# Graph thresholds of an eight-core GNN kernel: Gumbel noise handed over in block form, rows compared from wide to narrow

## The chip, the cores and the metric

The kernel runs on all eight cores of one Trainium2 chip. Each core owns 8 of the 64 batches of the output, and each builds the whole graph for itself, so the cores do not talk to each other. The metric is the device time in microseconds of the slowest core, and the median of several runs counts. TensorE is called PE here as in the profile, VectorE DVE, ScalarE ACT, GpSimd POOL, and SyncE, which issues all DMAs, SP.

## The reference

```
h   = relu(layernorm(x))                    # x: (64, 128, 1024), f32
avg = h averaged over the 64 batches        # one column of 128 per node, 1024 nodes
sim = (cosine(avg_i, avg_j) + 1) / 2        # 1024 x 1024
adj = (sim + gumbel[..., 0]) > (1 - sim + gumbel[..., 1])
nmask  = adj | adj.T | eye
common = nmask @ nmask.T
W   = adj * (adj_sym and common > 1 ? common / max(common) * common : 0)
Wn  = dinv[:, None] * W * dinv[None, :]     # dinv = column sums of W ** -0.5
y   = x + (Wn.T applied to (h @ adj_in) over the nodes) + bias
```

`gumbel` is a 1024 x 1024 x 2 f32 array, 8.4 MB. The comparison is done as cosine > gumbel1 - gumbel0; that difference is called the threshold.

## The kernel before

There are C = 8 chunks of 128 nodes; N = 1024. **Stage 1** streams all of x, 64 batches in 32 pairs, through nine slots of pairs in the tile `stream`. DVE takes the statistics (L678) and works out `rstd` and `shift` (L640 to L668) for groups of two pairs, the last two pairs being groups of their own. ACT writes relu(scale * x + shift) (L490). The sum over batches is shared: POOL adds the even batches 0 to 58 into `hsum` (L410, tile `node_sums`), PE adds the odd ones in PSUM with an identity matrix (L970), and DVE normalises the even batches 60 and 62 itself (`BY_VECTOR`, L729) and adds them (L734). DVE then adds PE's sum to `hsum` (L739).

**Stage 2** normalises the columns of `hsum`: ACT squares them (L518), PE sums over partitions (L1007), DVE and ACT form the inverse root of the eight column sums per partition (L741, L520, L709, L711, L742, L714, L722; tiles of 8 elements per partition, each waiting for the one ahead of it), PE spreads it over all partitions (`replicate`, L1014), DVE multiplies (L745).

**The thresholds.** SP issues the eight 1 MB pieces of `gumbel` (L364) behind the loads of x, into four slots (`gin`) that share memory with the stream. POOL subtracts the two planes, which lie interleaved (L418, 1024 elements per partition). Since adj.T is needed too, PE transposes threshold blocks on and above the diagonal (`turn_above`, L997) and ACT copies them from PSUM (`keep_turned`, L526).

**Stage 3**, rows of blocks i = 0 to 7, of i + 1 blocks each: PE forms the cosines of row i (L1030), DVE compares them with the threshold (L752, `adj`), with the transposed threshold (L755, `flip`), and takes the maximum of the two (L760, `nmask`); POOL sets the diagonal (L424). PE transposes both bit blocks (L1043) and ACT copies them to the upper triangle (L532, L534).

**Stage 4**, rows i = 0 to 7: PE forms `common` (L1060, bf16), ACT squares it (L546), PE transposes squares made earlier for the lower part (L1067), DVE makes the edges (L813, L774, L776) and POOL adds them up (L432). DVE counts two rows of the mask first (L794). DVE and ACT split the edges into two digits (`w_low` L789, `w_high` L559), POOL forms their sum (L442).

**Stage 5** scales `own`, the eight own batches, splits it likewise and forms 3 x 128 products of 512 columns on PE (L1148).

All engines run programs written out by hand; their order is the order of the code, and semaphores (`s_...`) tie them together. `s_above` counts POOL's subtractions, `s_scale` the inverse root, `s_unit` L745.

Of the kernel before, what the change touches and what calls it, by code (L numbers as in the profile page):

```python
# [32 lines left out]
ROUND = 2.0 ** 35  # L33


def gnn_core(nc, x, weight, bias, gumbel, out):
# [10 lines left out]
    GSLOTS = 4  # L47
# [32 lines left out]
    gum = gumbel.rearrange("(c p d) k -> c p (d k)", c=C, p=128)  # L80
# [3 lines left out]
    with ctx:  # L84
# [29 lines left out]
        xres = sb("xres", [128, XSLOTS, N])  # L114

        with nc.sbuf_tensor("stream", [128, 24 * N], FP32) as stream:
# [4 lines left out]
        GIN_PAIR = PAIRS - 9  # L123
        ABOVE_PAIR = GIN_PAIR + GSLOTS
        gin = xin[:, GIN_PAIR % XPAIRS:GIN_PAIR % XPAIRS + GSLOTS].rearrange("p s b n -> p s (b n)").rearrange(
            "p s (n k) -> p s n k", k=2)
        above = xin[:, ABOVE_PAIR % XPAIRS:ABOVE_PAIR % XPAIRS + C // 2].rearrange("p s b n -> p (s b) n")
        w_high = sb("w_high", [128, C, N], FP32R)
        w_low = sb("w_low", [128, C, N], FP32R)
        w_diff = sb("w_diff", [128, C, N], FP32R)  # L130

        with nc.sbuf_tensor("graph_tmp", [128, 6, N], FP32) as graph_tmp:
            pass
        low_edges, low_rounded = (graph_tmp[:, 2 * k:2 * k + 2, :] for k in (1, 2))
        h_digits = sb("h_digits", [128, 2, 3, N], FP32R)


        edge_sum = sb("edge_sum", [128, N])  # L140
        high_rounded = sb("high_rounded", [128, N])
# [9 lines left out]
        columns = sb("columns", [128, N])  # L151

# [14 lines left out]

        def above_bank(j):

            return bank({0: TURN_BANK, 2: DOT_BANK[0]}.get(j, 0), 2)  # L170
# [21 lines left out]
        flip = graph_tmp[:, 0:4, :].rearrange("p k n -> p (k n)").bitcast(BF16).rearrange("p (c n) -> p c n", c=C)  # L192
        turned = stream[:, 2 * XPAIRS * N:24 * N]

        def turned_blocks(k, n=1):
            return turned[:, 128 * k:128 * (k + n)]

        WIDE = C - 2  # L200
        APART = {0: WIDE * (C - 1) + 2, WIDE: WIDE * (C - 1) + 3}

        def turned_row(i):

            if i not in APART:
                return [(slice(0, 128 * (i + 1)), turned_blocks(WIDE * (i - 1), i + 1))]
            whole = [(slice(0, 128 * i), turned_blocks(WIDE * (i - 1), i))] if i else []
            return [*whole, (blk(i), turned_blocks(APART[i]))]

        def turned_column(j):  # L210

            column = turned_blocks(0, WIDE * (C - 1)).rearrange("p (c o) -> p c o", c=C - 1)
            if j == C - 1:
                return [(j, C, turned_blocks(WIDE * (C - 2) + j))]
            if j == C - 2:
                return [(j, j + 1, turned_blocks(APART[j])), (j + 1, C, turned_blocks(WIDE * (C - 2) + j))]
            if j == 0:
                return [(0, 1, turned_blocks(APART[0])), (1, C, column[:, :, blk(0)])]
            return [(j, C, column[:, j - 1:, blk(j)])]
# [11 lines left out]
        def square(i):  # L231

            start = 24 * N - 128 * (C - i) * (C - i + 1) // 2
            return stream[:, start:start + 128 * (C - i)]
# [10 lines left out]
        def rounded(i):  # L245
            k = i % ROUND_SLOTS
            return low_rounded[:, k, :] if k < 2 else high_rounded[:, :] if k == 2 else graph_tmp[:, k - 3, :]
# [13 lines left out]

        def h_count(n):

            return n + 1 - sum(k <= n for k in BY_VECTOR)

# [15 lines left out]
        s_h_vector = sem("s_h_vector")  # L281
# [14 lines left out]
        s_g = [sem(f"s_g{k}") for k in range(GSLOTS)]  # L296
# [3 lines left out]
        s_above_turned = sem("s_above_turned")  # L300
        s_turned_kept = sem("s_turned_kept")
# [6 lines left out]
        s_nm = sem("s_nm")  # L308
# [39 lines left out]
        def _(sp):  # L348
# [10 lines left out]
            for i in range(C):  # L359
                if i < GSLOTS:  # L360
                    sp.wait_ge(s_h, 2 * (GIN_PAIR + i) + 2)
                else:
                    sp.wait_ge(s_above, i - GSLOTS + 1)
                sp.dma_start(gin[:, i % GSLOTS, :, :].rearrange("p n k -> p (n k)"), gum[i, :, :]  # L364
                             ).then_inc(s_g[i % GSLOTS], 16)
# [25 lines left out]
        def _(pool):  # L391
# [21 lines left out]
            for i in range(C):  # L413
                pool.wait_ge(s_g[i % GSLOTS], 16 * (i // GSLOTS + 1))
                pool.wait_ge(s_h, h_count(2 * (ABOVE_PAIR + i // 2) + 1))
                if 2 * (ABOVE_PAIR + i // 2) in BY_VECTOR:
                    pool.wait_ge(s_h_vector, 1)
# [4 lines left out]
            for i in range(C):  # L422
                pool.wait_ge(s_both, i + 1)
                pool.affine_select(out=nmask[:, i, blk(i)], in_=nmask[:, i, blk(i)], compare_op=ALU.not_equal, fill=1.0,  # L424
                                   base=0, pattern=[[-1, 128]], channel_multiplier=1).then_inc(s_nm, 1)
# [10 lines left out]
            def difference(i):  # L436
                if i == UNDER_SQUARES:

                    pool.wait_ge(s_edge, C + 1)
# [32 lines left out]
        def _(act):  # L472
# [28 lines left out]
            for t, pairs in enumerate(GROUPS):  # L501
                for p in pairs:
                    for b in range(2):
                        if 2 * p + b not in BY_VECTOR:
                            relu(p, b)
# [16 lines left out]
            def keep_turned(j):  # L522
                act.wait_ge(s_above_turned, j + 1)
                for i0, i1, place in turned_column(j):
                    from_bank = above_bank(j)[:, 128 * (i0 - j):128 * (i1 - j)]
                    last = act.activation(place, by_chunk(from_bank) if i1 - i0 > 1 else from_bank, ACT.Copy)  # L526
                last.then_inc(s_turned_kept, 1)

            def upper(i):

                act.wait_ge(s_both_turned, i)
                act.activation(nmask[:, 0:i, blk(i)], by_chunk(turn_bank(0)[:, 0:128 * i]), ACT.Copy).then_inc(s_upper, 1)  # L532
                act.wait_ge(s_flip_turned, i)
# [3 lines left out]
            for j in range(C):  # L537
                keep_turned(j)
                if j >= 3:
                    upper(j - 2)  # L540
            upper(C - 2)
            upper(C - 1)

# [4 lines left out]
            def round_edges(i):  # L548

                act.wait_ge(s_edge, i + 1)  # L550
                if i >= ROUND_SLOTS:
                    act.wait_ge(s_low, i - ROUND_SLOTS + 1)
# [639 lines left out]
```

## Time and profile before

| | us |
|---|---|
| median of 3 runs | 306.7 |
| all three | 305.36, 306.7, 309.96 |
| span of the profiled execution, slowest core | 304.2 |
| spans of the eight cores | 302.2 to 304.2 |

The time of the profiled execution outside its span is not listed by itself; the median stands 2.5 us over the span. A row of the timeline has the start, the duration, the engine, the line, the operation, and output and input by tile; successive instructions of one kind are put together with their count, and a bracket gives the idle time ahead of the row and what ended it. PEclk is the granted TensorE clock, where 1.00 is 2.4 GHz and 0.50 is 1.2 GHz.

### The profile page before, as it was taken

To read this page: it belongs to the slowest core of one execution; us is meant where nothing else is said; L and a number is where in the kernel's file an instruction comes from. 1 tells how busy PE (TensorE), PEld (TensorE's weight loads), DVE (VectorE), ACT (ScalarE), POOL (GpSimd) and SP (SyncE) were. 2 spreads that over 40 slices of the span, in tenths; PEclk is the share of its full clock that TensorE was granted. 3 is DMA by queue.
4 is the path that set the end of the run, shared out by engine and by line. 5 is a ranking of instruction groups with operands and counts; after the bars stand their busy time and mean duration, and the time that the engine had idled before them with its cause. 6 is when DMAs were issued, how large, how long until landed. Compare 5 with 4: busy or idle time off the path is not lost.

```text
span 304.2 us, 3961 instructions; the slowest of 8 cores (302.2 to 304.2 us)
## 1 busy us (share of the span) xinstructions
PE 233.6 (77%) x993; PEld 157.6 (52%) x997; DVE 247.7 (81%) x436; ACT 147.2 (48%) x178; POOL 184.4 (61%) x106
## 2 busy tenths in 40 slices
PE   0009688888886658288999737997899999999992
PEld 0003244554442113185665425885587787787882
DVE  1589899999999998936977999699968768767845
ACT  1037777898997777041666871322313224214310
POOL 2007777667777669972102789339386966966651
PEclk9999999999999999859999975589599999999998
DMA  6799999999999997970000000001411313313411
GB/s 170 260 323 343 333 339 323 311 344 335 338 335 314 328 314 276 310 241 0 2 0 2 2 0 2 0 1 40 166 61 46 103 71 103 103 71 103 127 46 70
DMA packets 14277, 50.64 MB, mean 166 GB/s; under 512 B 1712, under 2 KB 2096, under 8 KB 13232
## 3 DMA queue, kind: packets, MB, share of 16 engines
q1 hardware_dynamic: 14256, 50.40, 50.5%
q8 instruction: 8, 0.13, 0.2%
q14 instruction: 13, 0.11, 0.1%
HBM read 46.20 MB, written 4.19 MB: 166 GB/s over the span
## 4 chain that ended last, share of the span: by engine, by line
PE 35%; DMA 25%; DVE 17%; issue 13%; ACT 5%; SPq 3%; DVEq 0%; ACTq 0%
DMA stream<-x 25%; PE ps L1148 24%; SPq L354 2%; DVE w_low L789 2%; PE ps L1109 2%; ACT stream L490 2%; PE ps L1060 2%; PE ps L1030 2%; DVE node_sums L734 2%; DVE shift L668 2%; PE ps L997 1%; DVE graph_tmp L776 1%; PE ps L1007 1%; DVE xres L776 1%; DVE h_digits L849 1%
## 5 line engine op out<-in xcount | busy, mean ns | idle before, releaser
L678 DVE BATCH_NORM_STATS2 stats<-stream 128x6 f32<-128x512 f32 x128 | 83.4, 674 | 13.1 <-DMA stream<-x 12.6
L410 POOL TENSOR_TENSOR node_sums<-node_sums,stream 128x1024 f32<-128x1024 f32 x26 | 61.3, 2359 | 23.4 <-ACT stream L490 21.5
L490 ACT ACTIVATE stream<-stream,shift,rstd 128x1024 f32<-128x1024 f32 (+1 forms) x55 | 64.3, 1215 | 15.0 <-DVE shift L668 15.0
L970 PE MATMUL ps<-stream,ident 128*128 128x512 f32 x112 | 54.3, 609 | 19.8 <-ACT stream L490 19.8
L970 PEld LDWEIGHTS ps<-stream,ident 128*128 128x128 f32 x112 | 19.1, 189 | 49.8 <-issue 49.8
L464 POOL TENSOR_TENSOR total<-total,columns 128x512 f32<-128x512 f32 x15 | 22.7, 1513 | 24.1 <-DVE total L923 24.1
L1148 PE MATMUL ps<-w_diff,h_digits 128*128 128x512 f32 x128 | 34.6, 416 | 2.9 <-DVE h_digits L849 2.9
L1148 PE MATMUL ps<-w_high,h_digits 128*128 128x512 f32 x128 | 31.5, 390 | 0.0
L1148 PE MATMUL ps<-w_low,h_digits 128*128 128x512 f32 x120 | 30.5, 396 | 0.4 <-DVE h_digits L845 0.2
L1148 PEld LDWEIGHTS ps<-w_diff,h_digits 128*128 128x128 f32 x128 | 25.6, 201 | 9.4 <-issue 4.0
L970 PE MATMUL ps<-own,ident 128*128 128x512 f32 x16 | 10.3, 792 | 24.0 <-ACT own L490 24.0
L1148 PEld LDWEIGHTS ps<-w_high,h_digits 128*128 128x128 f32 x128 | 24.0, 188 | 5.2
L468 POOL TENSOR_TENSOR xres<-total,xres 128x512 f32<-128x512 f32 x15 | 24.7, 1646 | 3.1 <-POOL total L464 3.1
L587 ACT ACTIVATE h_digits<-cut_h 128x1024 fp32r<-128x1024 f32 (+1 forms) x11 | 9.0, 825 | 35.5 <-DVE cut_h L841 35.5
L1148 PEld LDWEIGHTS ps<-w_low,h_digits 128*128 128x128 f32 x120 | 21.9, 188 | 7.6 <-issue 3.3
L442 POOL TENSOR_TENSOR w_diff<-w_high,w_low 128x1024 fp32r<-128x1024 f32 x7 | 18.5, 2657 | 10.5 <-DVE w_low L789 10.5
L920 DVE TENSOR_TENSOR first<-first,ps 128x512 f32<-128x512 f32 x15 | 10.2, 681 | 17.5 <-PE ps L1148 14.5
L410 POOL TENSOR_TENSOR node_sums<-node_sums,own 128x1024 f32<-128x1024 f32 x4 | 9.4, 2359 | 21.0 <-ACT own L490 20.7
L849 DVE SCALAR_TENSOR_TENSOR h_digits<-cut_h,h_digits 128x1024 fp32r<-128x1024 f32 (+1 forms) x9 | 20.0, 2233 | 0.7
L616 ACT ACTIVATE first<-ps 128x512 f32<-128x512 f32 x16 | 9.4, 593 | 22.5 <-PE ps L1148 22.5
L1060 PE MATMUL ps<-graph_bits 128*128 128x512 bf16 (+3 forms) x93 | 16.7, 324 | 3.7 <-DVE node L813 2.1
L970 PEld LDWEIGHTS ps<-own,ident 128*128 128x128 f32 x16 | 3.8, 257 | 29.7 <-issue 29.7
(117 smaller groups left out, 407.7 us busy)
## 6 DMA issues: line engine op xcount, KB each, us to landing
stream<-x SPq DMA_DIRECT2D x64, 512.0 KB, 15.4
stream<-gumbel SPq DMA_DIRECT2D x8, 1024.0 KB, 11.3
xres<-x SPq DMA_DIRECT2D x8, 512.0 KB, 4.8
out<-xres SPq DMA_DIRECT2D x15, 256.0 KB, 2.0
out<-xres SPq DMA_DIRECT2D x2, 128.0 KB, 1.9
w_sb<-weight SPq DMA_DIRECT2D x1, 64.0 KB, 8.3
bias_sb<-bias SPq DMA_DIRECT2D x1, 0.5 KB, 9.6
```

What stands on the lines that cost most here:

```text
L410: pool.tensor_tensor(hsum[:, :], hsum[:, :], h_of(p, 0), ALU.add).then_inc(s_pool_sum, 1)
L442: pool.tensor_tensor(w_diff[:, i, :], w_high[:, i, :].bitcast(FP32), w_low[:, i, :].bitcast(FP32), ALU.add).then_inc(s_diff, 1)
L464: pool.tensor_tensor(total[:, g % 2, :], total[:, g % 2, :], columns[:, half(f)], ALU.mult).then_inc(s_weighted, 1)
L468: pool.tensor_tensor(xres[:, n % XSLOTS, half(f)], total[:, g % 2, :], xres[:, n % XSLOTS, half(f)], ALU.add).then_inc(s_y, 1)
L490: act.activation(h_of(p, b)[:, cols], xin[:, p % XPAIRS, b, cols], ACT.Relu, bias=shift[:, n:n + 1], scale=rstd[:, n:n + 1]).then_inc(s_h, 1)
L616: act.activation(first[:, g % 2, :], ps[:, PRODUCT_BANKS[g % 2][0], :], ACT.Copy, scale=BASE + 1.0).then_inc(s_first, 1)
L678: return dve.bn_stats(stats[:, t % 2, c // 2, 6 * f:6 * f + 6], xin[:, p % XPAIRS, b, half(f)])
L849: dve.scalar_tensor_tensor(out=h_digits[:, n % 2, 2, cols], in0=cut_h[:, n % 2, cols], scalar=1.0 / BASE, in1=h_digits[:, n % 2, 1, cols]. ...
L920: dve.tensor_tensor(first[:, g % 2, :], first[:, g % 2, :], ps[:, diff, :], ALU.subtract).then_inc(s_second, 1)
L970: return pe.matmul(ps[:, f, :], ident[:, :], h_of(p, 1)[:, half(f)], start=p == 0, stop=True, skip_group_check=True)
L1060: return pe.matmul(common_bank(i)[:, cols], nmask[:, k, blk(i)], nmask[:, k, cols], start=k == 0, stop=k == C - 1)
L1148: last = pe.matmul(ps[:, PRODUCT_BANKS[g % 2][k], :], h_digits[:, n % 2, which, blk(c)], w_digit[:, c, half(g % 2)], start=c == 0, stop=c ...
```

## The change

1. The host hands `gumbel` over in two arrays: `diagonals` (the eight diagonal blocks, 1 MB) and `edges`, which for each row of blocks i = 7 to 1 holds the i blocks left of the diagonal and, transposed on the host, the i blocks above it, so that nothing but the diagonal blocks is transposed on the chip.
2. They go to a tile `thresholds` of their own, so the 14 DMAs for `edges` wait for no slot. POOL subtracts the planes of `diagonals` in two instructions of 512 elements, masks the diagonal in two more (`affine_select`, fill -3e38, which sets the diagonal of `nmask`; L424 goes), and subtracts the planes of each row in one instruction of 256 i elements, i = 7 to 1.
3. PE transposes only the eight masked diagonal blocks (`turn_diagonals`), after `replicate`.
4. Stage 3 runs from i = 7 to 0. `common` of row 0 is accumulated during it (`common_first`); the parts of rows 1 and 2 that were formed early are now formed in stage 4.
5. ACT normalises batches 60 and 62. POOL adds batch 60, PE adds batch 62. L729 and L734 go.
6. The rounding buffers get a slot for each row, so the waits on `ROUND_SLOTS` and `UNDER_SQUARES` go.

```diff
-    BY_VECTOR = (B - 4, B - 2)
-    ROUND_SLOTS = 5
-    UNDER_SQUARES = C - (C + 2) // 2
...
+        with nc.sbuf_tensor("thresholds", [128, C // 2, 4 * N], FP32) as thresholds:
+            pass
+        with nc.sbuf_tensor("rounds", [128, C, N], FP32) as rounds:
+            pass
...
+        def threshold_pairs(i):
+            m, at = (C - 1 - i, 0) if i >= LINES else (i, 2 * (2 * (C - 1 - i) + 1))
+            sides = thresholds[:, m, 128 * at:128 * (at + 2 * (2 * i + 1))].rearrange("p (s r) -> p s r", s=2)
+            return sides[:, :, 0:128 * i], sides[:, :, 128 * (i + 1):128 * (2 * i + 1)]
...
-                sp.dma_start(gin[:, i % GSLOTS, :, :].rearrange("p n k -> p (n k)"), gum[i, :, :]
-                             ).then_inc(s_g[i % GSLOTS], 16)
+            sp.wait_ge(s_h, 2 * DIAGONAL_PAIR + 2)
+            sp.dma_start(d_in.rearrange("p k c o -> p (k c o)"), diagonals).then_inc(s_d_in, 16)
+            for i in range(C - 1, 0, -1):
+                for place, source in zip(threshold_pairs(i), edge_sources(i)):
+                    sp.dma_start(place, source).then_inc(s_g[i], 16)
...
-            for p in range(PAIRS - 2):
+            for p in range(PAIRS - 1):
                 pool.wait_ge(s_h, 2 * p + 1)
...
-                pool.tensor_tensor(above[:, i, :], gin[:, i % GSLOTS, :, 1], gin[:, i % GSLOTS, :, 0], ALU.subtract
-                                   ).then_inc(s_above, 1)
+            pool.wait_ge(s_d_in, 16)
+            for k, upper in enumerate((True, False)):
+                rows = slice(LINES * k, LINES * (k + 1))
+                pool.tensor_tensor(diagonal_slots(upper, 0), d_in[:, 1, rows, :], d_in[:, 0, rows, :], ALU.subtract
+                                   ).then_inc(s_d_above, 1)
+            for k, upper in enumerate((True, False)):
+                pool.wait_ge(s_d_above, k + 1)
+                pool.affine_select(out=d_masked[:, LINES * k:LINES * (k + 1), :], in_=diagonal_slots(upper, 0),
+                                   compare_op=ALU.not_equal, fill=BELOW, base=0, pattern=[[0, LINES], [-1, 128]],
+                                   channel_multiplier=1).then_inc(s_d_masked, 1)
+            for i in range(C - 1, 0, -1):
+                ones_plane, zeros_plane = threshold_pairs(i)
+                pool.wait_ge(s_g[i], 32)
+                pool.tensor_tensor(ones_plane, ones_plane, zeros_plane, ALU.subtract).then_inc(s_above, 1)
...
-            for n in BY_VECTOR:
-                dve.tensor_scalar(h_of(n // 2, 0), xin[:, n // 2 % XPAIRS, 0, :], rstd[:, n:n + 1], shift[:, n:n + 1],
-                                  ALU.mult, ALU.add).then_inc(s_h_vector, 1)
-                bump(dve.scalar_tensor_tensor(out=hsum[:, :], in0=h_of(n // 2, 0), scalar=0.0, in1=hsum[:, :],
-                                              op0=ALU.max, op1=ALU.add))
+            dve.wait_ge(s_pool_sum, PAIRS - 1)
...
+            for f in range(2):
+                add(PAIRS - 1, f, 0)
...
+            replicate(6, 1)
+            turn_diagonals(0)
+            turn_diagonals(1)
+            cosines(C - 1)
+            cosines(C - 2)
...
+            for i in range(C - 3, -1, -1):
+                cosines(i)
+                if i + 3 < C:
+                    common_first(i + 3)
+                turn(i + 2)
+            common_first(2)
+            turn(1)
+            common_first(1)
+            last = common_first(0)
```

On POOL, from the last additions to `hsum` to the first of the edges. Before:

```order
14 L410 TENSOR_TENSOR node_sums<-node_sums,stream 128x1024 x26
15 L418 TENSOR_TENSOR stream<-stream 128x1024 x8
16 L424 AFFINE_SELECT graph_bits<-graph_bits 128x128 x8
17 L432 TENSOR_TENSOR edge_sum<-graph_tmp 128x1024
```

The same place on POOL after the change:

```order
14 L409 TENSOR_TENSOR node_sums<-node_sums,stream 128x1024 x27
15 L415 TENSOR_TENSOR thresholds<-stream 128x4x128 x2
16 L419 AFFINE_SELECT xres<-thresholds 128x512 x2
17 L425 TENSOR_TENSOR thresholds<-thresholds 128x2x896
18 L425 TENSOR_TENSOR thresholds<-thresholds 128x2x768
19 L425 TENSOR_TENSOR thresholds<-thresholds 128x2x640
20 L425 TENSOR_TENSOR thresholds<-thresholds 128x2x512
21 L425 TENSOR_TENSOR thresholds<-thresholds 128x2x384
22 L425 TENSOR_TENSOR thresholds<-thresholds 128x2x256
23 L425 TENSOR_TENSOR thresholds<-thresholds 128x2x128
```

One addition of `hsum` has come ahead of the subtractions, the eight equal subtractions have become two small and seven of falling width, and the masking stands ahead of the wide ones.

On PE, from the last additions of batches to the first transposed bits. Before:

```order
18 L970 MATMUL ps<-stream,ident 128x512 x24
19 L997 MATMUL ps<-ident,stream 128x128 x8
20 L1007 MATMUL ps<-ones,node_sums 128x1 x8
21 L997 MATMUL ps<-ident,stream 128x128 x13
22 L1014 MATMUL ps<-ident,node 128x128 x8
23 L1030 MATMUL ps<-node_sums 128x128
24 L1030 MATMUL ps<-node_sums 128x256
```

The same place on PE after the change (L942 is the former L970, L970 the former L1007, L977 the former L1014, L998 the former L1030):

```order
18 L942 MATMUL ps<-stream,ident 128x512 x26
19 L970 MATMUL ps<-ones,node_sums 128x1 x8
20 L977 MATMUL ps<-ident,node 128x128 x8
21 L987 MATMUL ps<-ident,xres 128x128 x8
22 L998 MATMUL ps<-node_sums 128x512 x3
23 L998 MATMUL ps<-node_sums 128x384
24 L998 MATMUL ps<-node_sums 128x512
```

Two additions have come in, the 21 transposes of thresholds around L1007 have gone, eight of diagonal blocks stand between `replicate` and the first cosines, and the first cosines are those of the widest row. A matmul of two f32 operands counts once here and twice in the profile.

On DVE, around the inverse root. Before:

```order
195 L739 TENSOR_TENSOR node_sums<-ps,node_sums 128x512 x2
196 L741 TENSOR_SCALAR node<-ps 128x8
197 L709 RECIPROCAL node<-node 128x8
198 L711 TENSOR_TENSOR node<-node 128x8
199 L742 TENSOR_SCALAR node<-node 128x8
200 L714 SCALAR_TENSOR_TENSOR node<-node 128x8
201 L722 SCALAR_TENSOR_TENSOR node<-node 128x8
202 L745 TENSOR_TENSOR node_sums<-ps,node_sums 128x512 x2
203 L752 TENSOR_TENSOR graph_bits<-ps,stream 128x128
```

The same place on DVE after the change:

```order
195 L695 RECIPROCAL node<-node 128x8
196 L697 TENSOR_TENSOR node<-node 128x8
197 L718 TENSOR_SCALAR node<-node 128x8
198 L700 SCALAR_TENSOR_TENSOR node<-node 128x8
199 L708 SCALAR_TENSOR_TENSOR node<-node 128x8
200 L721 TENSOR_TENSOR node_sums<-ps,node_sums 128x512 x2
201 L728 TENSOR_TENSOR graph_bits<-ps,thresholds 128x1024
```

The chain of small instructions is the same under other line numbers; the first comparison behind it is 1024 wide, where it was 128.

## Rows read from the trace of the kernel before

**Rows 1.** The page: engines' busy time, and the chain that ended last.

```profile
span 304.2 us, 3961 instructions; the slowest of 8 cores (302.2 to 304.2 us)
PE 233.6 (77%) x993; PEld 157.6 (52%) x997; DVE 247.7 (81%) x436; ACT 147.2 (48%) x178; POOL 184.4 (61%) x106
PE 35%; DMA 25%; DVE 17%; issue 13%; ACT 5%; SPq 3%; DVEq 0%; ACTq 0%
```

**Rows 2.** Timeline, the end of the sum over batches.

```profile
112.74 4.86 POOL L410 TENSOR_TENSOR node_sums<-node_sums,stream 128x1024 f32<-128x1024 f32 x2 [1.62 <-ACT stream L490]
114.00 8.77 PE L970 MATMUL ps<-stream,ident 128*128 128x512 f32 x16 [2.25 <-ACT stream L490]
...
115.09 2.36 ACT L490 ACTIVATE stream<-stream,shift,rstd 128x1024 f32<-128x1024 f32 x2
...
117.54 4.76 DVE L729 TENSOR_SCALAR stream<-stream,rstd,shift 128x1024 f32<-128x1024 f32 x2
117.55 9.33 POOL L418 TENSOR_TENSOR stream<-stream 128x1024 f32<-128x1024 f32 x4
...
125.30 2.66 DVE L734 SCALAR_TENSOR_TENSOR node_sums<-stream,node_sums 128x1024 f32<-128x1024 f32 x1 [0.17 <-DVE node_sums L734]
...
128.14 1.29 DVE L739 TENSOR_TENSOR node_sums<-ps,node_sums 128x512 f32<-128x512 f32 x2 [0.17 <-DVE node_sums L734]
```

**Rows 3.** Timeline, the inverse root and the first comparisons.

```profile
129.69 3.55 PE L1007 MATMUL ps<-ones,node_sums 128*128 128x1 f32 x16 [6.05 <-ACT node_sums L518]
...
133.01 1.89 POOL L418 TENSOR_TENSOR stream<-stream 128x1024 f32<-128x1024 f32 x1 [1.44 <-DMA stream<-gumbel]
133.10 3.01 PE L997 MATMUL ps<-ident,stream 128*128 128x128 f32 x13
133.35 0.17 DVE L741 TENSOR_SCALAR node<-ps 128x8 f32<-128x8 f32 x1 [3.93 <-PE ps L1007]
...
134.23 0.70 DVE L711 TENSOR_TENSOR node<-node 128x8 f32<-128x8 f32 x1
134.85 0.16 DVE L742 TENSOR_SCALAR node<-node 128x8 f32<-128x8 f32 x1
...
135.38 0.17 DVE L722 SCALAR_TENSOR_TENSOR node<-node 128x8 f32<-128x8 f32 x1
...
135.91 2.87 PE L1014 MATMUL ps<-ident,node 128*128 128x128 f32 x16
...
138.89 0.69 DVE L745 TENSOR_TENSOR node_sums<-ps,node_sums 128x512 f32<-128x512 f32 x1 [0.27 <-PE ps L1014]
...
140.30 0.29 DVE L752 TENSOR_TENSOR graph_bits<-ps,stream 128x128 bf16<-128x128 f32 x1 [0.71 <-PE ps L1030]
```

**Rows 4.** Timeline, a small DVE instruction beside a running addition of POOL.

```profile
179.02 3.15 POOL L432 TENSOR_TENSOR edge_sum<-edge_sum,graph_tmp 128x1024 f32<-128x1024 f32 x1 [0.62 <-ACT w_high L559]
...
179.94 2.25 DVE L804 TENSOR_SCALAR node<-node 128x8 f32<-128x8 f32 x1
```

**Rows 5.** PE's windows: us, busy time, granted clock, DMA share, GB/s.

```profile
117.00:117.50 0.50, 0.50 (x2) 0.64 0.82 344
...
137.00:138.00 1.00, 1.00 (x7) 0.58 0.00 0
...
199.00:200.00 1.00, 1.00 (x5) 0.86 0.00 0
```

**Rows 6.** Timeline, the end of the comparisons and the start of the edges.

```profile
149.67 1.96 PE L1030 MATMUL ps<-node_sums 128*128 128x512 f32 x4
...
155.34 0.69 DVE L760 TENSOR_TENSOR graph_bits<-graph_bits,graph_tmp 128x1024 bf16<-128x1024 bf16 x1
...
156.99 4.87 PE L1060 MATMUL ps<-graph_bits 128*128 128x512 bf16 x26
...
157.94 2.29 DVE L794 TENSOR_REDUCE node<-graph_bits 128x2 f32<-128x2048 bf16 x1 [1.91 <-ACT graph_bits L532]
...
161.35 0.29 DVE L813 TENSOR_REDUCE node<-ps 128x1 f32<-128x128 f32 x1 [1.12 <-ACT stream L546]
...
168.95 0.28 DVE L813 TENSOR_REDUCE node<-ps 128x1 f32<-128x128 f32 x1
```

**Rows 7.** Groups by shape: POOL masks one diagonal block.

```profile
L424 POOL TENSOR_SCALAR_AFFINE_SELECT graph_bits<-graph_bits 128x128 bf16<-128x128 bf16 x8 | 2.3, 292 | 15.9 <-DVE graph_bits L760 15.9
```

**Rows 8.** Timeline, PE around the second inverse root.

```profile
190.01 3.54 PE L1109 MATMUL ps<-ones,edge_sum 128*128 128x1 f32 x16
...
193.42 7.10 PE L967 MATMUL ps<-w_high,ones_r 128*128 128x512 f32 x18
```

More of the change, by code:

```diff
@@ L33, with gnn_core @@
 ROUND = 2.0 ** 35
-def gnn_core(nc, x, weight, bias, gumbel, out):
+BELOW = -3.0e38
+def gnn_core(nc, x, weight, bias, diagonals, edges_in, out):
     B, T, N = x.shape
@@ L210, in turned_column @@
[L210 to L219, printed above, removed]
+        LINES = C // 2
@@ new lines, in edge_sources, with diagonal_slots @@
+        def edge_sources(i):
+            size, start = 128 * 2 * 128 * i, 128 * 4 * 128 * (C * (C - 1) - i * (i + 1)) // 2
+            return [edges_in[start + k * size:start + (k + 1) * size].rearrange("(p s n) -> p s n", p=128, s=2)
+                    for k in range(2)]
+        def diagonal_slots(upper, side):
+            flat, line = thresholds[:, :, :].rearrange("p m n -> p (m n)"), 4 * C
+            if upper:
+                start, step = (C - 1) * (1 + 2 * side) + side, line - 1 - 2 * side
+            else:
+                start, step = 2 * (2 * (C - 1) + 1) + side, line - 3 + 2 * side
+            before = max(0, start + LINES * step - LINES * line)
+            window = flat[:, 128 * (start - before):128 * (start - before + LINES * step)]
+            return window.rearrange("p (m r) -> p m r", m=LINES)[:, :, 128 * before:128 * (before + 1)]
@@ L231, in square @@
         def square(i):
-            start = 24 * N - 128 * (C - i) * (C - i + 1) // 2
-            return stream[:, start:start + 128 * (C - i)]
+            start = 128 * (C * (C + 1) - (C - i) * (C - i + 1)) // 2
+            return squares[:, start:start + 128 * (C - i)]
         def common_bank(i):
@@ L295, in gnn_core @@
         s_unit = sem("s_unit")
-        s_g = [sem(f"s_g{k}") for k in range(GSLOTS)]
+        s_d_in = sem("s_d_in")
+        s_d_above = sem("s_d_above")
+        s_d_masked = sem("s_d_masked")
+        s_d_turned = sem("s_d_turned")
+        s_d_kept = sem("s_d_kept")
+        s_g = [sem(f"s_g{k}") for k in range(C)]
         s_above = sem("s_above")
@@ L967, in keep_warm, with add @@
                     pe.matmul(ps[:, bank_, :], lhs, rhs, start=True, stop=True)
[L969 to L970 removed]
+            def add(p, f, b=1):
+                return pe.matmul(ps[:, f, :], ident[:, :], h_of(p, b)[:, half(f)], start=p == 0, stop=True,
                                  skip_group_check=True)
             for p in range(PAIRS - 1):
[L974 removed]
+                pe.wait_ge(s_h, 2 * p + 2)
                 add(p, 0)
@@ L1060, in common, with common_first @@
                 return pe.matmul(common_bank(i)[:, cols], nmask[:, k, blk(i)], nmask[:, k, cols],
-                                 start=k == 0, stop=k == C - 1)
+                                 start=k == C - 1, stop=k == 0)
+            def common_first(k):
+                pe.wait_ge(s_upper, C - 1 - k)
+                pe.wait_ge(s_both, C - k)
+                for f in range(2):
+                    last = common(0, f, k)
+                return last
             def turn_squares(j):
@@ L1094, in _ @@
                 for f in range(2):
-                    if HALF * (f + 1) > 128 * i and (i >= 3 or f == 1):
-                        for k in range(C):
+                    if i and HALF * (f + 1) > 128 * i:
+                        for k in range(C - 1, -1, -1):
                             last = common(i, f, k)
```

216 lines of the change are left out of this document (73 added, 143 removed).

## The prediction

> **What bounds the kernel now.** I read the page first. No engine is the bound by itself: DVE is busy 81% of the span and PE 77%, and the chain that ended last is spread over PE, DMA, DVE and idle time [rows 1]. So the kernel is a row of stages with one hand-over after another, and I went through the timeline stage by stage. All that the change touches lies between 112 and 187 us; the 117 us behind that are stage 5, in which nothing is altered but line numbers, and the statistics ahead of it are the same too.
>
> In that stretch the path is: DVE's two normalisations and two additions (117.54 to 127.96), then the sum of the halves at 128.14 [rows 2]; ACT's squares, column sums on PE (129.69, 3.55 us), the small DVE chain from 133.35 to 135.55, PE's `replicate` until 138.78, the last multiplication until 139.58, and the first comparison at 140.30 [rows 3]; comparisons until 156.03, then a turn of the widest row, DVE's count and the first edge work at 161.35 [rows 6]. POOL's subtractions lie beside it.
>
> **The change part by part.** I work against this execution, whose span is 304.2 us; the median of 306.7 stands 2.5 us above it, and I add what comes out to the median.
>
> *Sum over batches.* DVE's 10.4 us go. What is late next is PE: its 16 additions run without a gap from 114.00 to 122.77 [rows 2]. Four more (batch 62) cost 0.43 us each at the high clock, a figure near the 8.77 / 16 = 0.55 of the row, which has its first 3.2 us at the low clock [rows 2, 5]. So PE ends at 124.5, its first half at 123.7. ACT's two more relus of 1.18 us end batch 62 at 119.8 and the last half at about 121.4, and POOL's addition of batch 60 runs from 117.6 to 119.95: both ahead of PE. The sum of the halves starts at 123.8 instead of 128.14: **4.3 us earlier**.
>
> *Column sums.* They start at 125.3, 0.8 us after PE's last addition, so I take the high clock for them; the 3.55 us of before followed six idle microseconds. At half the time they end at about 127.2, with 3.5 us as the other end. The chain's first instruction that has both inputs in SBUF (L711) is asked for 0.9 us later, as before: at 128.2.
>
> *Small chain against POOL.* Here is the step that decides. An 8-element instruction of DVE takes 0.16 us (L742, L722). But L711, the same size, took 0.70 us and ended at 134.93 just as POOL's subtraction (133.01 + 1.89) ended at 134.90 [rows 3]. L804, also 8 elements, took 2.25 us and ended at 182.19, POOL's addition at 182.17 [rows 4]. L729, begun at 117.54, needed 4.76 us for two, and during it POOL's instructions came in turn with DVE's [rows 2]. So such an instruction waits until the running POOL instruction ends, and POOL, if it has more work, comes in again ahead of DVE's next. Before, POOL was starved by DMA there (1.44 us idle ahead of 133.01 [rows 3]) and the chain met one short rest of an instruction. The Trainium skill, "SBUF — State Buffer", section "🔬 SBUF: two separate sides", says the port pair of the two is an exclusive lock held for a whole instruction; by that rule, too, the length of POOL's instruction is what counts, and the rows agree (2.25 us for 8 elements).
>
> After the change POOL has no hole. It ends `hsum` at 119.95, and by then the data are near: DMA moved 344 GB/s until it ran out of slots [rows 5], and now all 8.4 MB are asked for in a row, so I estimate the last of it by 131 us and each row ahead of POOL's turn. POOL's additions of 1024 elements take 2.36 us (half of 4.86 for two, less overlap) [rows 2], so 2.3 ns an element. Two diagonal subtractions of 512: 2.36, until 122.3. Two maskings of 512 elements: one block of 128 takes 0.29 [rows 7], so between 0.6 and 2.3 us for both; I take 2.0, until 124.3. Then row 7, 1792 elements, 4.1 us, until 128.4; row 6, 3.5 us; row 5, 2.95; row 4, 2.36; row 3, 1.8.
> L711, asked for at 128.2, runs at 128.4 to 128.6. POOL takes row 6, until 132.1; L742 runs until 132.3. POOL takes row 5, until 135.2; L714 runs until 135.4. POOL takes row 4, until 137.75; L722 until 137.9. The inverse root stands at 137.9 instead of 135.55: **2.4 us later**, though it began 5 us earlier. Bounds: with the 1.89 us of the interleaved subtraction [rows 3] as the rate and cheap maskings, the four waits end at 134.75 (0.8 us earlier than before). With column sums of 3.5 us the chain begins one POOL instruction later and ends behind row 3 at 139.5 (4.0 later). I take the middle, since the contiguous additions are the nearest row.
>
> *Up to the first comparison.* From the inverse root to the end of the multiplication were 4.03 us [rows 3], at the low clock; PE has now idled for 10 us, so the same: 141.95. `replicate` ends at 141.15, then eight transposes at 0.23 us (3.01 / 13 [rows 3]): 143.0, 1.05 us behind the multiplication. The cosines of row 7 are 1.96 us at the high clock [rows 6] and up to 3.9 at the low. Once busy, PE got the high clock back after 3.2 us in one place and after 8 us in another (114.00 to 117.2, 129.69 to 137.8 [rows 2, 3, 5]); it would fall in the middle of these cosines, so 2.8 us. First comparison at about 145.95 instead of 140.30: **5.65 us later**.
>
> *Comparisons.* The 24 DVE instructions are the same in shapes but for one split less: 15.7 us. Before, from the first comparison to the first edge work were 21.05 us, as the widest row came last: 1.9 idle, 2.29 for the count, 1.1 idle [rows 6]. Now the last turn is one block (ACT's copy of 128 elements about 0.3 us), and `common` of row 0 is done: 16.1 + 2.29 = 18.4, **2.65 us less**. POOL's subtractions end at about 141.5, ahead of them, so no wait is added there; the comparisons read PSUM anyway.
>
> *Edges.* Row 1 needs all its 16 products, row 2 too. At 4.87 / 26 = 0.19 us each [rows 6] (0.22 for 512 columns) PE needs 3.1 + 2.7 + 2.3 us for rows 1 to 3 and 1.2 for their transposes. That brings ACT's square of row 3 to 27 us after the first comparison, where DVE's own work would have it at 18.4 + 7.6 = 26.0 (168.95 - 161.35 [rows 6]): **1.0 us given back**. From there the order is as before.
>
> *The dropped slot waits* cost nothing: L554 for row 5 and L442 for row 3 were let go by other work. The masking on POOL of 0.29 us a row lay beside longer DVE work.
>
> Sum: +5.65 - 2.65 + 1.0 = +4.0, so **310.7 us**. A measurement here tells about 2% from no change, that is 300.6 to 312.8.
>
> **The rivals.**
> *A, faster: the chain does not meet POOL.* If POOL's long instructions wait for data, or let a small DVE instruction in, the root stands at 128.9. `replicate` then ends at 131.0 to 132.1, first comparison at 134.1 (high clock) to 137.4 (low). Against 140.30 that is -6.2 to -2.9, with -1.65 from the rest: 298.9 to 302.2. For it: the comparison side is faster in every other term, and no row has a POOL instruction of over 1024 elements. Against: each row above shows a wait to the very end of POOL's instruction, and DMA is ahead.
> *B, in between: DVE gets two instructions per turn.* L742 follows L711 with no wait; if it slips in too, one turn of 2.4 to 3.5 us goes: 303 to 307.
> *C, slower by over 2%: the clock stays low into the comparisons.* After 190.01 PE ran nearly without a gap and was at the high clock only in 199 to 200 [rows 5, 8]. If it rises later than 9 us after 138, the cosines of row 7 cost 3.9 (+1.1), those of row 6 just miss DVE (+0.3) and those of row 5 with the turn of row 7 behind them cost about 1.5 us more: 313.6. It decides from a rise after about 147 us.
>
> **How the numbers follow.** Main case 0.60, 307 to 312.8. A 0.20, of it a bit over half under 300.6. B 0.10. C 0.10. Faster by over 2%: 0.15; slower by over 2%: 0.11; within: 0.74. The range of 301.5 to 313.0 takes in the main case, B and the edges of A and C, some 0.8. Since cases of both signs are in it, the likeliest one's own range is 307 to 312.8.
>
> **What would show it.** The sum of the halves at 123 to 125. DVE's L697, L718, L700 and L708 at 2 to 4 us each, each ending with a POOL row of L425; that is the test, for if they take 0.2 us it is rival A. The first comparison (L728) at 144 to 148, the first L785 18 to 19 us behind it, and PE's L1022 without a gap after the comparisons. It would be wrong if POOL's wide rows ran at another rate than 2.3 ns, or if L425 had an idle time ended by DMA.

## The result and the profile after

The changed kernel takes 309.13 us (median of 4 runs, 308.74 to 310.24), the kernel before 306.37 us (4 runs, 305.36 to 309.96). The ratio is 1.0094 with a 95% interval of 1.0059 to 1.013: slower by 0.9% (2.8 us between the medians), clear of noise and well inside 2%. Ratios, here and in the table of the experiments, are formed from executions within 1.5% of the fastest one of their kernel; three of the four of e3_pieces lie above that, so it has none. The spans of the eight cores in the profiled execution are 305.4 to 307.1 us, that of the slowest core is 307.1 against 304.2 before.

The timeline of the changed kernel from the last column of the sum over batches to the first comparison, in the order of the prediction's steps:

```profile
118.33 5.39 PE L942 MATMUL ps<-stream,ident 128*128 128x512 f32 x12 [0.31 <-ACT stream L487]
119.65 2.50 POOL L415 TENSOR_TENSOR thresholds<-stream 128x512 f32<-128x512 f32 x2
122.10 1.23 POOL L419 TENSOR_SCALAR_AFFINE_SELECT xres<-thresholds 128x512 f32<-128x512 f32 x2
122.96 0.69 DVE L715 TENSOR_TENSOR node_sums<-ps,node_sums 128x512 f32<-128x512 f32 x1 [5.75 <-PE ps L942]
123.29 16.14 POOL L425 TENSOR_TENSOR thresholds<-thresholds 128x1792 f32<-128x1792 f32 x7
...
124.52 1.92 PE L970 MATMUL ps<-ones,node_sums 128*128 128x1 f32 x16 [0.81 <-ACT node_sums L514]
...
127.12 0.20 DVE L695 RECIPROCAL node<-node 128x8 f32<-128x8 f32 x1 [0.40 <-ACT node L516]
127.42 3.24 DVE L697 TENSOR_TENSOR node<-node 128x8 f32<-128x8 f32 x1
130.59 2.92 DVE L718 TENSOR_SCALAR node<-node 128x8 f32<-128x8 f32 x1
133.60 2.19 DVE L700 SCALAR_TENSOR_TENSOR node<-node 128x8 f32<-128x8 f32 x1
135.90 1.65 DVE L708 SCALAR_TENSOR_TENSOR node<-node 128x8 f32<-128x8 f32 x1
137.70 3.75 PE L977 MATMUL ps<-ident,node 128*128 128x128 f32 x16 [11.26 <-DVE node L708]
...
145.34 1.23 DVE L728 TENSOR_TENSOR graph_bits<-ps,thresholds 128x1024 bf16<-128x1024 f32 x1 [3.09 <-PE ps L998]
```

Beside [rows 2] and [rows 3]: the sum over batches is taken up at 122.96 instead of 128.14, and the column sums take 1.92 us instead of 3.55. Then four instructions on 8 elements take 3.24, 2.92, 2.19 and 1.65 us, where before their kin took 0.70, 0.16, 0.17 and 0.17. These are POOL's rows 6, 5, 4 and 3 on the same core, each read in a short window of its own:

```profile
127.22 3.42 POOL L425 TENSOR_TENSOR thresholds<-thresholds 128x1536 f32<-128x1536 f32 x1
130.59 2.88 POOL L425 TENSOR_TENSOR thresholds<-thresholds 128x1280 f32<-128x1280 f32 x1
133.43 2.35 POOL L425 TENSOR_TENSOR thresholds<-thresholds 128x1024 f32<-128x1024 f32 x1
135.72 1.81 POOL L425 TENSOR_TENSOR thresholds<-thresholds 128x768 f32<-128x768 f32 x1
```

They end at 130.64, 133.47, 135.78 and 137.53, and the four DVE instructions at 130.66, 133.51, 135.79 and 137.55. Each POOL row starts where the one ahead of it ends, so no data were missing. The other cores show the same four durations within 0.02 us, but for one first wait of 2.83 us, on core 6. There the first instruction was asked for later in row 6, and it ended with that row all the same:

```profile
127.14 3.42 POOL L425 TENSOR_TENSOR thresholds<-thresholds 128x1536 f32<-128x1536 f32 x1
...
127.45 0.20 DVE L695 RECIPROCAL node<-node 128x8 f32<-128x8 f32 x1 [0.40 <-ACT node L516]
127.76 2.83 DVE L697 TENSOR_TENSOR node<-node 128x8 f32<-128x8 f32 x1
```

The reciprocal (L695), which has one input, took 0.20 us in the middle of this POOL row. One input is not what frees an instruction, however: L718 has one too, and took 2.92 us.

And the end of the comparisons with the start of the edges, to hold against [rows 6]:

```profile
161.99 2.29 DVE L766 TENSOR_REDUCE node<-graph_bits 128x2 f32<-128x2048 bf16 x1 [1.40 <-ACT graph_bits L525]
...
164.20 0.28 DVE L785 TENSOR_REDUCE node<-ps 128x1 f32<-128x128 f32 x1
...
166.99 0.29 DVE L785 TENSOR_REDUCE node<-ps 128x1 f32<-128x128 f32 x1 [1.38 <-ACT graph_tmp L535]
...
169.70 0.29 DVE L785 TENSOR_REDUCE node<-ps 128x1 f32<-128x128 f32 x1 [1.22 <-ACT graph_tmp L535]
...
172.85 0.28 DVE L785 TENSOR_REDUCE node<-ps 128x1 f32<-128x128 f32 x1
```

The first comparison is 5.0 us later than before, the first edge work 2.85 us later, row 3 of the edges 3.9 us later, and it stays 3.9 later to the last edge (L794 at 190.94; the same instruction before, L822, at 187.04).

### The profile page after: what moved, and what is told of

The parts are those of the page before. It is cut to its first block, busy times and chain, and to the rows that moved or that the text cites. A ratio compares the mean times of both kernels' runs of the same rounds, so it can differ in the third digit from the quotient of the medians.

```text
span 307.1 us, 3865 instructions; the slowest of 8 cores (305.4 to 307.1 us)
## 1 busy us (share of the span) xinstructions
PE 232.6 (76%) x973; PEld 153.9 (50%) x973; DVE 246.0 (80%) x431; ACT 145.8 (47%) x172; POOL 186.4 (61%) x102
## 4 chain that ended last, share of the span: by engine, by line
PE 43%; DVE 19%; DMA 13%; issue 11%; ACT 10%; SPq 2%; DVEq 0%; ACTq 0%
PE ps L1112 24%; DMA stream<-x 13%; ACT stream L487 7%; PE ps L942 6%; PE ps L956 4%; DVE w_low L762 3%; PE ps L1073 2%; PE ps L1022 2%; DVE thresholds L731 2%; DVE graph_bits L728 1%; DVE shift L654 1%; DVE graph_tmp L751 1%; PE ps L977 1%; SPq L355 1%; DVE node L697 1%
## 5 line engine op out<-in xcount | busy, mean ns | idle before, releaser
L409 POOL TENSOR_TENSOR node_sums<-node_sums,stream 128x1024 f32<-128x1024 f32 x27 | 63.7, 2361 | 23.5 <-ACT stream L487 21.5
L487 ACT ACTIVATE stream<-stream,shift,rstd 128x1024 f32<-128x1024 f32 (+1 forms) x57 | 66.4, 1215 | 14.8 <-DVE shift L654 14.8
L942 PE MATMUL ps<-stream,ident 128*128 128x512 f32 x116 | 56.2, 610 | 20.2 <-ACT stream L487 20.2
L942 PEld LDWEIGHTS ps<-stream,ident 128*128 128x128 f32 x116 | 19.8, 189 | 51.5 <-issue 51.5
L942 PE MATMUL ps<-own,ident 128*128 128x512 f32 x16 | 10.3, 789 | 22.8 <-ACT own L487 22.8
L432 POOL TENSOR_TENSOR graph_tmp<-graph_tmp 128x1024 f32<-128x1024 f32 x2 | 5.5, 2752 | 29.8 <-DVE graph_tmp L751 29.8
L1022 PE MATMUL ps<-graph_bits 128*128 128x512 bf16 (+3 forms) x96 | 17.8, 325 | 2.2 <-DVE node L785 2.2
## 6 DMA issues: line engine op xcount, KB each, us to landing
thresholds<-edges SPq DMA_DIRECT2D x2, 896.0 KB, 18.4
```

The lines of the kernel that those rows point to most:

```text
L487: act.activation(h_of(p, b)[:, cols], xin[:, p % XPAIRS, b, cols], ACT.Relu, bias=shift[:, n:n + 1], scale=rstd[:, n:n + 1]).then_inc(s_h, 1)
L942: return pe.matmul(ps[:, f, :], ident[:, :], h_of(p, b)[:, half(f)], start=p == 0, stop=True, skip_group_check=True)
L1022: return pe.matmul(common_bank(i)[:, cols], nmask[:, k, blk(i)], nmask[:, k, cols], start=k == C - 1, stop=k == 0)
```

## The experiments

The theory (1): the root's small DVE instructions each wait for the end of a long POOL instruction. The rival (2): the loss lies in the wide rows first, the transposes of the diagonal and PE's clock. All runs below come with runs of the kernel before on the same chip, and ratios are to those.

| run | median us | ratio to before, 95% |
|---|---|---|
| e1_held | 301.23 | 0.9834 (0.9805 to 0.9863) |
| e2_held_early | 301.35 | 0.9846 (0.9821 to 0.9871) |
| e3_pieces | 313.76 (306.39 to 314.2) | none |
| e4_batches | 302.93 | 0.9894 (0.9864 to 0.9924) |
| e5_pieces_apart | 301.39 | 0.9834 (0.9787 to 0.9881) |
| e6_held_warm | 299.22 | 0.9774 (0.9731 to 0.9816) |
| e7_held_early_warm | 299.61 | 0.9774 (0.9733 to 0.9815) |
| e8_all | 298.07 | 0.9722 (0.97 to 0.9744) |

**e1_held: POOL's rows 6 to 1 wait for the root.**

```diff
                 pool.wait_ge(s_g[i], 32)
+                if i == C - 2:
+                    pool.wait_ge(s_scale, 1)
```

> The changed kernel, with one wait more: POOL takes row 6 and the narrower ones only when the first inverse root stands (s_scale), row 7 as before. Theory 1 (the four small DVE instructions of the root each wait for the end of a long POOL instruction): row 7 ended at 127.27 and the chain's first such instruction is asked for at 127.42, so the four take 0.2 us each, the root stands at about 128.3 instead of 137.55, and the first comparison is at 133.6 (high clock of PE) to 137 (low). The subtractions then run beside the first comparisons and may cost one to three microseconds there, at the maxima (L735, both inputs in SBUF). 298 to 302 us. Theory 2 (the loss is in the wide rows coming first, the diagonal transposes and PE's low clock, and POOL only happens to run there): within 1 us of 309.1.

```profile
127.80 0.20 DVE L697 RECIPROCAL node<-node 128x8 f32<-128x8 f32 x1 [0.40 <-ACT node L518]
128.10 0.17 DVE L699 TENSOR_TENSOR node<-node 128x8 f32<-128x8 f32 x1
128.19 0.17 DVE L720 TENSOR_SCALAR node<-node 128x8 f32<-128x8 f32 x1
128.46 0.17 DVE L702 SCALAR_TENSOR_TENSOR node<-node 128x8 f32<-128x8 f32 x1
128.73 0.17 DVE L710 SCALAR_TENSOR_TENSOR node<-node 128x8 f32<-128x8 f32 x1
129.04 12.72 POOL L427 TENSOR_TENSOR thresholds<-thresholds 128x1536 f32<-128x1536 f32 x6 [1.09 <-DVE node L710]
129.04 3.75 PE L979 MATMUL ps<-ident,node 128*128 128x128 f32 x16 [1.93 <-DVE node L710]
...
136.75 1.23 DVE L730 TENSOR_TENSOR graph_bits<-ps,thresholds 128x1024 bf16<-128x1024 f32 x1 [3.16 <-PE ps L1000]
```

One wait more, and the kernel is 7.9 us faster than the changed one (309.13 to 301.23) and 1.7% faster than the kernel before. All four instructions take 0.17 us, and the root stands at 128.90 instead of 137.55. The wide rows still come first here, the transposes still stand behind `replicate`, and `replicate` still takes 3.75 us: theory 2 is out as the cause of the slowdown. The first comparison came at the slow end of what was expected, since PE's clock was low: from the root to it are 7.85 us on this core and 6.5 to 7.4 on the others. The maximum of the first row (L737, both inputs in SBUF) now runs beside POOL's held rows: it took 0.73 us on this core and 1.17 to 2.08 on the others.

**e3_pieces: the same subtractions in 28 instructions of 256 elements.**

```diff
-                pool.tensor_tensor(ones_plane, ones_plane, zeros_plane, ALU.subtract).then_inc(s_above, 1)
+                for k in range(i):
+                    last = pool.tensor_tensor(ones_plane[:, :, blk(k)], ones_plane[:, :, blk(k)],
+                                              zeros_plane[:, :, blk(k)], ALU.subtract)
+                last.then_inc(s_above, 1)
```

> The changed kernel, POOL's seven subtractions cut into 28 of 256 elements, in the same place and order and of the same sum. Theory 1 (a DVE instruction waits for the end of the one POOL instruction that runs): each of the four waits falls to at most 0.75 us, the root stands at about 130.4 instead of 137.55; PE's clock is low by then: 302 to 304 us. Theory 3 (POOL's load as such slows DVE down, however it is cut): 309 us or a little more, as POOL is busy for at least as long.

In the root it went as theory 1 has it on seven cores of the profiled execution, and not on the eighth. Two timelines of the same execution, first core 0 of the seven, then the slowest:

```profile
122.56 19.15 POOL L426 TENSOR_TENSOR thresholds<-thresholds 128x256 f32<-128x256 f32 x28
...
126.68 0.72 DVE L700 TENSOR_TENSOR node<-node 128x8 f32<-128x8 f32 x1
...
138.49 3.77 DVE L738 TENSOR_TENSOR graph_bits<-graph_bits,thresholds 128x1024 bf16<-128x1024 bf16 x1
```

```profile
123.31 19.09 POOL L426 TENSOR_TENSOR thresholds<-thresholds 128x256 f32<-128x256 f32 x28
...
127.78 14.64 DVE L700 TENSOR_TENSOR node<-node 128x8 f32<-128x8 f32 x1
142.35 0.16 DVE L721 TENSOR_SCALAR node<-node 128x8 f32<-128x8 f32 x1
```

The seven cores have spans of 301.7 to 305.4 us, the eighth has 311.7. Its first small instruction waited until 142.42, and POOL's last piece ended at 142.40: not the one that was running but all that were left, 22 pieces of 0.71 us. Its granted clock, 0.923, lies among those of the others (0.922 to 0.929), so the clock is not the reason. In three of four executions one or two cores, not always the same, stood 8 to 10 us over the middle of the others, so the median is 313.76; only one of these executions was profiled.

The seven cores met the same thing later. Their first maximum, L738, has both inputs in SBUF and takes 0.69 us in the changed kernel (L735), where POOL is done by then. Here it took 2.72 to 3.77 us, and on each of them it ended 0.55 us after the very last of POOL's pieces (on core 0 at 142.26, the last piece at 141.71), so four or five pieces went ahead of it. That is one reason why even the fourth execution, at 306.39, lies above my 302 to 304.

So the wait does shorten with the piece: the small instructions took 0.2 to 0.8 us on seven cores, which theory 3 doesn't allow. But "to the end of the POOL instruction that runs" is not the whole rule. Where the pieces follow each other without a wait, DVE may get its turn after one piece or only after all that are left, and what decides between the two is not shown. My price for this kernel missed for that reason.

**e5_pieces_apart: each piece waits for the end of the one before** (the diff shows what the loop of e3 gains, without the new semaphore and its counter).

```diff
+                    if k < i - 1:
+                        pieces[0] += 1
+                        last.then_inc(s_piece, 1)
+                        pool.wait_ge(s_piece, pieces[0])
+                    else:
+                        last.then_inc(s_above, 1)
+                        pool.wait_ge(s_above, C - i)
```

> The cut subtractions again (28 of 256 elements, run e3), but POOL waits for the end of each before it issues the next. In e3 the small DVE instructions took 0.2 to 0.8 us on seven cores, and on one core the first of them took 14.64 us, to the end of POOL's whole row of 28. Theory 4: DVE can lose the turn for good where POOL's instructions follow without a wait between them; with the wait no core shows a DVE instruction over 1 us, all cores lie within some 3 us, and the time is 303 to 305 us, stable. Rival: the wait changes nothing, since what decides is only how many instructions POOL has, and most runs are again at 313 us.

The spans of all cores in all four executions are 296.8 to 299.6 us, the four times 301.12 to 301.49, 1.6 us under my range. The small instructions of its slowest core:

```profile
129.22 0.52 DVE L708 TENSOR_TENSOR node<-node 128x8 f32<-128x8 f32 x1
129.66 0.16 DVE L729 TENSOR_SCALAR node<-node 128x8 f32<-128x8 f32 x1
129.92 0.68 DVE L711 SCALAR_TENSOR_TENSOR node<-node 128x8 f32<-128x8 f32 x1
130.71 0.17 DVE L719 SCALAR_TENSOR_TENSOR node<-node 128x8 f32<-128x8 f32 x1
```

With a hole of 0.2 us between POOL's instructions no core is left waiting, and two of the four find it free; on no core does one of the four take over 0.68 us, or the first maximum over 1.05. POOL has as much work as in the changed kernel and is at it during the whole root (on this core from 124.66 to 149.99); only the length of one instruction and the holes are different. So POOL's load as such is not what slows the root. The length alone (e3) shortens the waits in the root on most cores, and the holes are needed to make that hold on all.

**e4_batches: the kernel before with part 5 alone** (batches 60 and 62 on ACT, POOL and PE).

```diff
-    BY_VECTOR = (B - 4, B - 2)
+    BY_VECTOR = ()
...
-            for p in range(PAIRS - 2):
+            for p in range(PAIRS - 1):
...
+            pe.wait_ge(s_h, B - 1)
+            for f in range(2):
+                add(PAIRS - 1, f, 0)
```

> The kernel before with part 5 of the change alone: ACT normalises batches 60 and 62, POOL adds 60, PE adds 62, DVE's L729 and L734 go. By my working the sum of the halves starts 4.3 us earlier (123.8). POOL's subtractions start 2.4 us later, and four of them run until 127.5, after which it waits for data, so that the root meets little of them. 302 to 304 us. Rival: the later subtractions hold up the transposed thresholds and so the comparisons, and all is given back: 306 us.

```profile
124.08 0.69 DVE L739 TENSOR_TENSOR node_sums<-ps,node_sums 128x512 f32<-128x512 f32 x1 [6.15 <-PE ps L970]
...
128.56 1.92 POOL L418 TENSOR_TENSOR stream<-stream 128x1024 f32<-128x1024 f32 x1 [0.75 <-DMA stream<-gumbel]
128.63 1.87 DVE L742 TENSOR_SCALAR node<-node 128x8 f32<-128x8 f32 x1
...
136.07 0.29 DVE L752 TENSOR_TENSOR graph_bits<-ps,stream 128x128 bf16<-128x128 f32 x1 [1.02 <-PE ps L1033]
...
138.38 1.89 POOL L418 TENSOR_TENSOR stream<-stream 128x1024 f32<-128x1024 f32 x1 [0.76 <-DMA stream<-gumbel]
138.48 1.95 DVE L760 TENSOR_TENSOR graph_bits<-graph_bits,graph_tmp 128x256 bf16<-128x256 bf16 x1
```

1.1% faster than before. The sum starts at 124.08, 4.1 us earlier, and the first comparison 4.2 us earlier. One of the root's small instructions met a subtraction here too: L742 took 1.87 us and ended at 130.50, POOL's at 130.48. The edges start at 159.15, only 2.2 us earlier, as the comparisons now meet POOL's last subtractions (L760 at 138.48, 1.95 us). So part 5 brings 3 us by itself, and the other parts together, as they were made, turn that into a loss of 2.8. With POOL held (e1) those other parts bring 1.7 us over e4, 300.33 to 301.64 against 302.64 to 303.4 on the same chip.

**e2_held_early: e1, and the diagonal transposes ahead of `replicate`** (diff against e1).

```diff
-            replicate(6, 1)
             turn_diagonals(0)
             turn_diagonals(1)
+            replicate(6, 1)
```

> As the run before, and PE transposes the masked diagonal blocks ahead of replicate, in the idle time in which the root is worked out. Theory 1: the transposes leave the path between replicate and the cosines (1.0 us), and PE's idle time ahead of replicate falls from 2 us to about 1, so that it keeps the high clock: 297 to 300 us, 0.5 to 3 us under the run before. Rival: the transposes were hidden behind the multiplication of DVE, and the time is that of the run before.

No gain: 301.35. The transposes did leave the path, but on the slowest core PE's clock was low for longer. Windows of PE on the slowest core of e2, then of e1 (us, busy, granted clock, DMA share, GB/s):

```profile
127.60:128.00 0.40, 0.40 (x5) 0.70 1.11 284
...
135.00:136.00 1.00, 1.00 (x3) 0.50 0.00 0
```

```profile
135.00:136.00 1.00, 1.00 (x3) 0.88 0.00 0
```

In e2 the clock fell at about 127.8, in the middle of the transposes (0.70 in the window), in e1 at about 128.4 (0.70 in 128 to 129), while PE was idle. Ahead of it PE had done only the column sums, in e2 the first transposes too, since its last 512-column addition ended (124.4 in e1, 124.5 in e2). In e1 the clock rose soon after 135, in e2, with a pause of 0.94 us ahead of the cosines, only at about 138 (0.75 in 137 to 139). From the root to the first comparison are 8.7 us on two cores of e2, this one among them, and 5.7 to 6.9 on the other six, where e1 has 6.5 to 7.9. Most cores gained, but the slowest one sets the time, and it didn't.

**e6_held_warm and e7_held_early_warm: matmuls that nobody reads in PE's pauses.** The first is e1 with one ahead of the column sums and two behind them, the second e2 with one ahead of the sums and one behind the transposes (each f32, 512 columns). The diff shows what e6 has over e1.

```diff
+            pe.wait_ge(s_kept, OWN)
+            keep_warm(4, ident[:, :], own[:, 0, half(0)], 1)
             for j in range(C):
...
             last.then_inc(s_col, 1)
+            keep_warm(0, ident[:, :], own[:, 0, half(0)], 2)
```

> Run e1 (rows 6 to 1 of POOL held until the root stands) with three f32 matmuls of 512 columns that nobody reads on PE: one ahead of the column sums and two behind them, in the time in which PE waits. In e1 PE's granted clock fell at about 128.3, and replicate (3.75 us against 1.95 at the high clock), the transposes and half of the first cosines ran at the low one; the first comparison was at 136.75. If real work in the gap keeps the clock: first comparison at 133 to 134, 297.5 to 299 us. Rival: the clock falls all the same, 301.2 us or a little above.

> Run e2 (held, and diagonal transposes ahead of replicate) with one idle f32 matmul of 512 columns ahead of the column sums and one behind the transposes. If the clock is kept: the transposes are off the path too, first comparison at 132.5 to 133.5, 297 to 298.5 us. If the clock falls all the same: 301.3 us, as e2, whose cosines of the first row took 5.5 us for both rows at the low clock.

```profile
130.16 2.02 PE L981 MATMUL ps<-ident,node 128*128 128x128 f32 x16
...
135.19 1.23 DVE L730 TENSOR_TENSOR graph_bits<-ps,thresholds 128x1024 bf16<-128x1024 f32 x1 [2.21 <-PE ps L1002]
...
137.65 1.65 DVE L737 TENSOR_TENSOR graph_bits<-graph_bits,thresholds 128x1024 bf16<-128x1024 bf16 x1
```

In e6 the clock is 1.00 in every window from 124 to 140, `replicate` takes 2.02 us instead of 3.75, and from the root to the first comparison are 5.2 us on all eight cores (130.02 to 135.19 here) instead of 6.5 to 7.9 in e1. The first comparison stands later than the 133 to 134 that I expected, as this core began its sum of the halves 1.1 us later than e1's. By the medians the kernel gains 2.0 us, and at 299.22 it is just above my 299. Some is given back: L737 takes 1.65 us, as the comparisons now start while POOL subtracts. e7 is level with e6 (298.89 to 299.83 against 299.13 to 300.29) and above the 297 to 298.5 that I expected of it: it also has 5.2 us from the root to the first comparison, so the transposes were no longer on the path in e6 either.

**e8_all: e7, with the held rows in pieces of at most 512 elements, each after the end of the one before** (the code of e5 with two blocks a piece, row 7 whole).

> Run e7 with POOL's rows 6 to 1 in pieces of at most 512 elements, each after the end of the one before. In e7 the maxima of the first two rows (L737, both inputs in SBUF) took 1.64 and 1.28 us instead of 0.69 and 0.62, as POOL's held subtractions ran beside them. If it is the length of POOL's instruction again, both fall below 1.2 us: 298 to 299.5 us, up to 1.3 us under e7. Rival: POOL gets done later (14 us instead of 13.1), and a comparison waits for its thresholds: 299.6 us or above.

```profile
134.98 1.23 DVE L743 TENSOR_TENSOR graph_bits<-ps,thresholds 128x1024 bf16<-128x1024 f32 x1 [2.21 <-PE ps L1014]
...
137.44 0.87 DVE L750 TENSOR_TENSOR graph_bits<-graph_bits,thresholds 128x1024 bf16<-128x1024 bf16 x1
```

The maxima are at 0.87 and 0.92 us (1.64 and 1.28 in e7), and the time is 298.07 us (1.5 us under e7, on another chip): 2.8% faster than the kernel before, 3.6% faster than the changed one by the medians.

## Why the prediction was right, point by point

- *Sum over batches.* Forecast 123.8, measured 122.96. PE was next, as said, but it was at the high clock from the start of its last additions here (1.00 in 114 to 118, where it was 0.50 from 114 to 117 before), and the last step of the statistics began 0.4 us earlier in this execution (L654 at 116.15; the same step before, L668, at 116.55).
- *Column sums.* 1.92 us, forecast 1.9.
- *Small chain against POOL.* The mechanism is shown: by e1 from the one side, by e5 from the other. Forecast root 137.9, measured 137.55. Two terms in it missed and cancelled, and that the value came so near is luck. POOL was faster than I took: both maskings 1.2 us instead of 2.0, 1792 elements in 3.98 instead of 4.1 us. And so row 7 had ended, at about 127.27, when the first instruction was asked for at 127.42; it did not catch the last 0.2 us of row 7 but nearly the whole of row 6. The turns were rows 6, 5, 4, 3 instead of 7, 6, 5, 4. Row 4 ended at 135.78 where I had 137.75, 2.0 us less, and the turn of row 3 added 1.8. The last of the four, at 1.65 us, is under the 2 to 4 that I gave as the sign. The rule that DVE gets in after one POOL instruction held in this kernel, but e3 shows that it doesn't hold wherever POOL has more work.
- *To the first comparison.* 7.8 us behind the root, forecast 8.05. `replicate` ended 3.9 us behind the root where I had 3.25, the cosines were shorter; the clock rose at about 144, inside the cosines of row 7 (0.56 in 142 to 144, 1.00 in 144 to 146).
- *Comparisons.* 18.86 us to the first edge work, forecast 18.4.
- *Edges.* PE does set the pace of rows 1 and 2: DVE waits 1.38 and 1.22 us for ACT's squares, and ACT waited 2.11 and 1.90 us for PE ahead of them (L535 at 165.97 and 168.78). From the first edge work to row 3 are 8.65 us, forecast 8.6.
- *The sum.* +3.9 us at row 3, forecast +4.0, but +2.9 in the span and +2.8 in the medians. The step that missed is "from there the order is as before". It took PE's clock and the last stores to be as before, and they were not. PE's first products follow on 18 matmuls that nobody reads (`keep_warm`, L939). These began 3.9 us later than before but took 6.46 us instead of 7.10 [rows 8], as more of them ran at the high clock: they began at 197.32 and the clock was 1.00 from 202, while before they began at 193.42 and it rose in 199 to 200 (0.86) [rows 5]. So the products came 3.3 us later (203.62 against 200.35). DVE's last instruction is 3.5 us later (304.38 against 300.91). The remaining 0.6 us came back in the last two stores, which landed in 1.9 us where it was 2.5 before. These are two profiles of different cores; whether the same terms make up the difference of the medians is not shown.

```profile
197.32 6.46 PE L939 MATMUL ps<-w_high,ones_r 128*128 128x512 f32 x18
203.62 3.82 PE L1112 MATMUL ps<-w_high,h_digits 128*128 128x512 f32 x16
```

- *The rivals.* A had the right price for a chain that doesn't meet POOL at the low clock, 302.2 us: e1 gives 301.23. B is out, since DVE got one instruction per turn on all cores. C did not occur.
- *The dropped slot waits* were taken as free; no run tested that part by itself.

The Trainium skill, "SBUF — State Buffer", section "Who interferes with whom", states as a rule that a DVE instruction with two SBUF inputs contends with a GpSimd instruction that reads SBUF. The trace agrees: on core 6, within one POOL row, L697 with two inputs took 2.83 us and L695 with one 0.20. In e3 a wait lasted for many POOL instructions (14.64 us, 22 pieces).

## What to carry to other kernels

Look for small instructions of DVE on the path, with two inputs in SBUF (L697, L700, L708 here) or in the form of `tensor_scalar` (L718), and ask what POOL does at that moment: each may cost the whole length of a POOL instruction, and a chain of four costs four. Data that arrive earlier, or larger POOL instructions, can so make a kernel slower. The cure is a wait that holds POOL back for the length of the chain (e1), or short POOL instructions that each wait for the one before (e5). Short instructions without that wait are not a cure: e3 was slower than the kernel they came from in three of four executions.

## What the runs showed of the hardware that I had not expected

- A DVE instruction can be kept out for more than one POOL instruction. Where 28 of them of 0.7 us followed without a wait (e3), it happened on all eight cores of the profiled execution: on one the root's first instruction took 14.64 us, on seven the first maximum took 2.72 to 3.77, each to the end of POOL's last piece. With a wait and 0.2 us between the pieces (e5) no instruction of the root took over 0.68 us and no first maximum over 1.05.
- PE's granted clock fell from 2.4 to 1.2 GHz in e2 at about 127.8 while PE was busy with transposes; ahead of them it had done the column sums, and its last 512-column matmul had ended at 124.5. It stayed at 2.4 GHz in e6, where one 512-column matmul was put in ahead of the column sums and two behind them.
